# Moving a pair of transposes, a projection and two ScalarE copies within the software-pipelined loop of an attention and expert kernel

## The edit

In step p, TensorE runs yt2 of chunk p-4 ahead of qk of chunk p-1 instead of behind it, and pr of chunk p-4 ahead of vg of chunk p-1 instead of behind it. ScalarE runs the copy y2 ahead of the second w_hi of the step instead of behind it.

```diff
@@ tensor, loop over p
                 if on(p - 3):
                     inter(p - 3)
                 mxa(p)
+                if on(p - 4):
+                    yt2(p - 4)
                 if on(p - 1):
                     qk(p - 1)
                 if on(p - 4):
-                    yt2(p - 4)
+                    pr(p - 4)
                 if on(p - 1):
                     vg(p - 1)
-                if on(p - 4):
-                    pr(p - 4)
                 if on(p - 3):
                     pv(p - 3)
@@ scalar, loop over p
                 w_hi(2 * (p - 5))
                 w_scale(2 * (p - 5) + 1)
-                w_hi(2 * (p - 5) + 1)
                 if on(p - 4):
                     y2(p - 4)
+                w_hi(2 * (p - 5) + 1)
                 if on(p):
                     xh(p)
```

## What the kernel has to compute

```
xn  = layernorm(x)
q, k, v = split(xn @ w_attn.T)                 # 16 heads of 16
q, k = elu(q) + 1, elu(k) + 1
# causal linear attention, in chunks of 128 tokens
num = mask(q k^T) v + q S ;  den = mask(q k^T).sum + q z
S, z = S + k^T v, z + k.sum
y   = num / (den + 1e-6)
att = y @ w_proj.T
e*  = argmax(xn @ gate_w.T + gate_b + expert_bias)      # one of 8 experts a token
ffn = relu(xn @ w1[e*] + b1[e*]) @ w2[e*] + b2[e*]       # 256 -> 1024 -> 256
out = x + att + ffn
```

## Baseline

| | |
|---|---|
| time, median of 3 | 549.51 us (545.9 to 550.78) |
| profiled execution: its time, its span | 550.78 us, 549.0 us |
| busy, share of the span: TensorE, VectorE, GpSimd, ScalarE | 88%, 74%, 52%, 51% |
| the stretch 100 to 200 us, busy: TensorE, VectorE, ScalarE, GpSimd | 98.37, 87.53, 80.80, 77.50 us |
| granted TensorE clock in that stretch | 1.00 of full speed |
| chain that ended last, share of TensorE | 80% |
| 100 to 200 us: VectorE idle before the residual add L691, waiting for pr (L449) | 4.5 us in 12 waits |
| 100 to 200 us: ScalarE idle before the copy y2 (L990), waiting for yt2 (L441) | 4.1 us in 11 waits |

### Its profile

The page is one execution under the profiler, slowest core; times in us unless marked ns, Lnnn a source line. Parts: engine busy times, 40 slices in busy tenths (PEclk is TensorE's granted clock), DMA queues, the critical chain, the costliest instruction groups (busy, mean ns, idle before and its releaser), DMA issues.

```text
span 549.0 us, 17451 instructions
## 1 busy us (share of the span) xinstructions
PE 484.5 (88%) x6065; PEld 394.8 (72%) x6065; DVE 405.8 (74%) x869; ACT 280.1 (51%) x535; POOL 287.8 (52%) x480
## 2 busy tenths in 40 slices
PE   4499999999999999999862499899989989989991
PEld 1378888788878888888741388688868868868871
DVE  2768898888988898888777477677757667676671
ACT  0446878878787878878652033233323333333330
POOL 3645788777777877777434323433432433433321
PEclk9579999999999999999995599999999999999997
DMA  8322655665566556653332212222121221120100
GB/s 283 120 79 70 211 156 193 184 206 182 163 194 192 177 164 213 199 151 132 116 113 100 76 31 69 60 64 79 55 62 59 70 73 59 60 78 22 32 6 0
DMA packets 34016, 62.44 MB, mean 114 GB/s; under 512 B 5517, under 2 KB 9998, under 8 KB 33808
## 3 DMA queue, kind: packets, MB, share of 16 engines
q1 hardware_dynamic: 28944, 48.74, 28.4%
q0 software_dynamic: 4992, 12.60, 7.7%
HBM read 50.57 MB, written 13.50 MB: 117 GB/s over the span
## 4 chain that ended last, share of the span: by engine, by line
PE 80%; DVE 10%; issue 5%; ACT 2%; DMA 1%; POOL 1%; DVEq 0%; POOLq 0%; ACTq 0%
PE ps L550 20%; PE ps L564 19%; PE ps L341 6%; PE ps L379 6%; PE ps L408 6%; PE ps L449 6%; PE ps L355 4%; PE ps L392 3%; PE ps L422 2%; DVE AR L663 2%; PE ps L435 2%; PE ps L528 2%; PE ps L362 1%; PE ps L441 1%; PE ps L314 1%
## 5 line engine op out<-in xcount | busy, mean ns | idle before, releaser
L550 PEld LDWEIGHTS ps<-AR,W 128*128 x1872 | 131.7, 99 | 39.9 <-issue 1.0
L564 PE MATMUL ps<-W,ST 128*128 x624 | 150.8, 326 | 7.0 <-DVE AR L918 3.7
L550 PE MATMUL ps<-AR,W 128*128 128x128 f16 x1872 | 155.8, 221 | 0.8 <-ACT AR L1034 0.8
L1141 POOL DMA_INDIRECT out<-AR x39 | 39.6, 1016 | 130.0 <-DVE AR L918 130.0
L886 DVE SCALAR_TENSOR_TENSOR ST<-ps,TAs,B1S 128x512 f32<-128x512 f32 x78 | 58.5, 750 | 57.6 <-PE ps L550 56.9
L1043 ACT ACTIVATE ST<-ST 128x512 f16<-128x512 f32 x78 | 49.3, 631 | 99.9 <-DVE ST L886 96.4
L663 DVE TENSOR_TENSOR AR<-ps,CT 128x512 f32<-128x512 f32 x128 | 82.1, 684 | 12.1 <-PE ps L379 11.6
L1101 POOL TENSOR_TENSOR W<-ST,W 128x512 f16<-128x512 f32 x64 | 74.5, 1165 | 26.6 <-ACT W L997 26.2
L1092 POOL TENSOR_SCALAR AR<-AR,CT 128x256 f32<-128x256 f32 x64 | 58.7, 927 | 15.2 <-DVE AR L657 15.2
L898 DVE SCALAR_TENSOR_TENSOR ST<-ST 128x512 f16<-128x512 f32 x78 | 53.8, 690 | 15.7 <-ACT ST L1043 15.7
L1136 POOL DMA_INDIRECT AR<-scr,AR x39 | 45.4, 1165 | 28.6 <-issue 11.0
(11 more groups left out here) (144 smaller groups left out, 756.2 us busy)
## 6 DMA issues: line engine op xcount, KB each, us to landing
ST<-in_w SPq DMA_DIRECT2D x128, 256.0 KB, 4.3
scr<-XR SPq DMA_DIRECT2D x32, 256.0 KB, 2.1
XR<-in_x SPq DMA_DIRECT2D x32, 128.0 KB, 4.7
AR<-in_b SPq DMA_DIRECT2D x1, 1024.0 KB, 4.9
AR<-in_wall SPq DMA_DIRECT2D x1, 776.0 KB, 4.5
AR<-scr,AR POOLq DMA_INDIRECT x39, 3.5
out<-AR POOLq DMA_INDIRECT x39
AR<-in_wp SPq DMA_DIRECT2D x1, 256.0 KB, 4.8
```

Of the source, the lines that this page charges most:

```text
L550: a = e.matmul(dst, W[:, off:off + 57472][:, bass.ds(at[s], 128)], XT16[s % 2][:, xl * 256 + k * 128:xl * 256 + (k + 1) * 128], start=(n = ...
L564: a = e.matmul(PS[4 + s % 2][:, 0:w], src[h % 4][:, fs], W[:, off:off + 57344 + w][:, bass.ds(at[s], w)], start=(f == 0 and w == 512), sto ...
```

## Measured

The edit cost 0.52% of the run time.

| | before | after |
|---|---|---|
| median of 20 runs each | 549.14 us (545.66 to 551.02) | 552.10 us (548.54 to 553.32) |
| ratio | | 1.0052, 95% interval 1.0029 to 1.0075 |
| profiled execution: its time, its span | 550.78 us, 549.0 us | 551.49 us, 549.7 us |

The change costs 3 us. So the loop is compared from step to step: the table gives the mean time from one y1 copy on ScalarE (L984) to the next, worked out from the timelines of both kernels, from step 4 to step 35. Three names for what follows: inter (L392) is a TensorE product of chunk p-3 that runs between yt1 and the place where yt2 now stands, a batch's first chunk has no inter, and phi (L657) is VectorE's elu(q) + 1 and elu(k) + 1.

What follows compares the result with a forecast made beforehand. The prediction took TensorE, busy 98.37 us between 100 and 200 us, to bound the kernel where the change acts. Its terms, 4 + 2.4 - 3, made it about 3 us slower: 552.5 us, range 545 to 558.5 us.

Steps and rivals of the forecast that it cites:

- TensorE sets the pace, the waits of VectorE and ScalarE are not on the path: Between 100 and 200 us, VectorE's 4.5 us and ScalarE's 4.1 us of waits should mostly go, without changing the time.
- 0.2 us lost in 20 ordinary steps, 4 us: In ordinary steps yt2 behind inter waits for the division and begins at 153.55, 0.2 us later than qk did: 4 us.
- 0.6 us lost in four steps without inter, 2.4 us: In batches' first steps and the tail, only 0.5 us of waiting for xT hides the division: about 0.6 us lost each.
- 0.4 us won in each of the eight fourth steps, in which an expert's scale is found, 3 us: In every fourth step mxa hides the division and vg, behind pr, no longer waits 0.25 us: about 0.4 us won each.
- The strongest way to the other side: The division ends before inter, and the 0.4 us gain spreads to ordinary steps: about 542 us; no chance of its own given.

## Afterwards

### Why the prediction was right, and which of its terms were mis-sized

The forecast was 552.5 us, 3 us slower than before; measured were 552.1 us against 549.1, a ratio of 1.0052 (1.0029 to 1.0075).

The main cause of the slowdown is that TensorE, which sets the pace of the loop, now waits for VectorE's division before the transposes yt2, where it used to have the q and k products (qk) to do meanwhile: yt2 begins 0.05 us behind the division's end, 1.17 us behind the start of the product before it, where qk used to begin at 0.89 us. With yt2 alone moved, the loop from step 4 to 35 became 6.1 us longer than before. With yt2 set between the halves of qk and all else as changed, it became 3.5 us shorter than before, and the kernel took 545.2 us against 548.2. With the division left out and yt2 in its changed place, ordinary steps fell from 7.98 to 7.67 us, which is the 7.68 us of before.

- "TensorE sets the pace, the waits of VectorE and ScalarE are not on the path": right. From 100 to 200 us VectorE's 4.5 us of waiting for pr fell to 0.2, and ScalarE's 4.1 us for yt2 to 0.3. In the same stretch VectorE's wait for the scores, an earlier TensorE product, went up from 4.5 to 10.2 us. Ordinary steps won nothing by either: with yt2 in the middle of qk and the other two moves kept, they took 7.68 us, as before.
- "0.2 us lost in 20 ordinary steps, 4 us": mechanism right, size short. It is 0.30 us in 18 steps, 5.4 us; the other two of the 20, steps 33 and 34, have no qk, so nothing changes place there. The failed part is where the loss was counted from. Inter, the product between yt1 and yt2, was taken to occupy TensorE to the end of its row, 153.35 us, but the next product had already begun at 153.18; starts of neighbours are what a pipelined TensorE should be timed by. Inter's start to the next start grew from 0.89 to 1.17 us, which is 0.28. The trace's own key says that the ends of matmuls are modelled. The Trainium skill ("Perfetto Trace Analysis", section "Tensor Engine Instruction (MATMUL, LD_WEIGHTS)") says the same, that the end is an estimate while the start is reported; the trace agrees, with rows of TensorE that overlap by 0.17 us here. The hand-over was taken as 0.14 us and measured 0.05 (division done at 153.83, yt2 at 153.88), which made the miss smaller.
- "0.6 us lost in four steps without inter, 2.4 us": it is 0.48 us in three steps, 1.4 us. The hand-over was shorter here too, and the wait for xT that went away was 0.57 us, not 0.5. The tail step that was counted with them (step 35) has no qk at all, so nothing changes place there; step 34, which has none either, took 6.63 us in both kernels.
- "0.4 us won in each of the eight fourth steps, in which an expert's scale is found, 3 us": 0.29 us on average, 2.3 us. The wait of vg for the scale (0.25 us) went as forecast, the rest was less. In three of the eight (12, 20 and 28) only 0.22 to 0.23 us was won, where VectorE's normalisation now takes 1.12 to 1.13 us in place of 0.48.
- Not forecast, and so a term put at nothing: step 33, the one behind the last product of qk, whose phi (VectorE's elu of q and k) stands behind the routing work, fell from 9.89 to 8.13 us. About 0.67 us of this is TensorE's wait for phi (1.72 to 1.05 us). The rest goes mostly with the clock: behind the longer wait the granted clock was 0.66 over 5 us, a mixture of 1.2 and 2.4 GHz, and yt1 to yt2 took 2.6 us; behind the shorter one it was 1.00, and they took 1.6 us. With the change in every fourth step alone, so not in step 33, step 33 fell to 8.12 us; with yt2 alone moved it stayed at 9.87. That it was the earlier residual add which let the routing work begin sooner fits the trace (the add of step 32 begins 1.58 us ahead of the next scores instead of 0.90), but was not tested by itself.

So the terms 4 + 2.4 - 3 = 3.4 were in truth 5.4 + 1.4 - 2.3 - 1.8 = 2.7 us. The sum was near partly by luck: a loss that was sized too small met a gain that had not been seen. The strongest way to the other side, that the division would end before inter because VectorE starts earlier, fell: VectorE got ahead, but the division waits for yt1, which is TensorE's own work, so it begins as late as ever (0.67 us behind yt1's start, in both kernels).

### What to carry to other kernels

On an engine that sets the pace, an instruction that needs another engine's answer should stand behind work at least as long as the round trip: here about 1 us from the transposes' end over three small VectorE operations back, hidden when half of qk (0.67 us) stood in between in addition to inter, and not by inter alone. A small instruction can be set in the middle of a long product; that kept the gains and took 3 us off the time instead of adding 3. Waits that vanish on engines with slack say nothing about the time; look for steps unlike the common one (every fourth, the first of a batch, the one behind the last qk), where all of this change's gains and a fifth of its loss lay.

### What the runs showed of the hardware that had not been expected

- TensorE's granted clock returned to full speed at another moment in each profiled execution. It was 1.00 up to 15 us; from 20 to 30 us, behind 6.5 us in which TensorE was idle, it was 0.50 in the kernel before and 0.67 to 0.68 in the kernel after, and from 30 to 35 us 0.68 and 0.98. This is ahead of the first changed step, which ScalarE reached at 38.88 us before and at 37.27 us after. The kernel after thus gained 1.6 us ahead of its loop and 0.5 us behind it, which leaves 0.7 us of the 2.8 us that its loop takes longer. The spread of one kernel's times over 5 us may come from the same; that is not shown, as each kernel has a trace of one execution only. The Trainium skill ("TensorE: Matmul & The Clock Gate", section "What's actually happening") says that the same kernel warms at different points from run to run; the traces are in keeping with it, by the 1.6 us between two kernels that do the same work up to there.
- An idle gap of 1.72 us in step 33 was followed by work at the lower clock, in the kernel before and with yt2 alone moved (1.73 us); a gap of 1.05 us was not, in the kernel after and with the change in every fourth step alone. Ahead of the gap TensorE was busy for 4.74 of 5 us before and for 5.00 of 5 us after, at a granted clock of 1.00 in both. That the gap's length decides was not tested by itself.
- VectorE's normalisation L606, 0.41 us by its median, took 1.42 us in steps 8, 16 and 24 before, and 1.12 to 1.14 us in the six fourth steps 8 to 28 after. These are the cases in which it ran beside nearly the whole of one of GpSimd's w_lo (L1101), and it ended 0.14 to 0.15 us behind it each time. In step 16 before, L606's row begins 0.12 us ahead of w_lo's, while GpSimd's preceding instruction still ran (until 139.41 us). Step 16 before, and then after:

```profile
139.26 1.42 DVE L606 TENSOR_SCALAR AR<-XR,mv,rsn 128x256 f32<-128x256 f32 x1
139.38 1.16 POOL L1101 TENSOR_TENSOR W<-ST,W 128x512 f16<-128x512 f32 x1
```

```profile
139.50 1.16 POOL L1101 TENSOR_TENSOR W<-ST,W 128x512 f16<-128x512 f32 x1
139.68 1.13 DVE L606 TENSOR_SCALAR AR<-XR,mv,rsn 128x256 f32<-128x256 f32 x1
```

  Step 16 with the change in fourth steps alone, where it took 1.42 us again, shows what that costs: the residual add behind it comes late, at 140.05 us, and TensorE's next scores wait 0.25 us for it. The Trainium skill ("SBUF — State Buffer", section "Who interferes with whom") says that a VectorE tensor_scalar in a two-port mode and a GpSimd instruction exclude each other for a whole instruction. The trace is in keeping with that, with 1.42 us against 0.41; no run here took GpSimd's work away, so it is not shown.
